# The third score tile of a step is issued behind the attend

**Profiler page.** The page is one execution under the profiler, slowest core; times in us unless marked ns, Lnnn a source line. Parts: engine busy times, 40 slices in busy tenths (PEclk is TensorE's granted clock), DMA queues, the critical chain, the costliest instruction groups (busy, mean ns, idle before and its releaser), DMA issues. The chain is left out here.

```text
span 3026.9 us, 71090 instructions
## 1 busy us (share of the span) xinstructions
PE 2661.2 (88%) x26258; PEld 1384.6 (46%) x26258; DVE 1978.9 (65%) x2256; ACT 1790.0 (59%) x3076; POOL 1725.3 (57%) x1146
## 2 busy tenths in 40 slices
PE   3698898989889998888998889899879999998889
PEld 1244444444444444444444444444345555554886
DVE  6776777767677776767767677777166555553434
ACT  1366666666666666666666666666636565664302
POOL 3366776767677777766677676777732332332230
PEclk7799999999999999999999999999989999999899
DMA  4000111000011000011000011101000000000442
GB/s 160 22 23 23 33 28 28 23 23 22 23 39 28 23 23 23 23 26 41 23 23 22 23 25 28 37 22 37 1 1 1 1 1 1 1 1 2 114 108 111
DMA packets 76685, 92.09 MB, mean 30 GB/s; under 512 B 14528, under 2 KB 47296, under 8 KB 75968
## 3 DMA queue, kind: packets, MB, share of 16 engines
q1 hardware_dynamic: 76352, 87.37, 11.0%
HBM read 28.33 MB, written 8.39 MB: 12 GB/s over the span
## 5 line engine op out<-in xcount | busy, mean ns | idle before, releaser
L437 POOL TENSOR_TENSOR pair_sum<-probs 128x1024 f32<-128x1024 f32 x512 | 1208.7, 2361 | 663.0 <-ACT probs L511 663.0
L511 ACT ACTIVATE probs<-ring_ps 128x512 f32<-128x512 f32 x2048 | 1133.1, 601 | 495.9 <-PE ring_ps L711 487.4
L855 DVE TENSOR_REDUCE part_max<-quad_ps 128x4 f32<-128x2048 f32 x512 | 1169.0, 2283 | 203.0 <-PE quad_ps L701 199.3
L711 PE MATMUL ring_ps<-q_stack,k_stack 97*128 97x256 f16 x4096 | 678.4, 278 | 115.4 <-DVE q_low L874 41.8
L723 PE MATMUL avs_ps<-probs,v_keys 128*32 128x256 f32 x8224 | 557.7, 389 | 1.9 <-POOL pair_sum L437 1.9
L711 PEld LDWEIGHTS ring_ps<-q_stack,k_stack 97*128 97x128 f16 x4096 | 286.7, 98 | 551.8 <-issue 189.4
L1158 POOL TENSOR_TENSOR prob_part<-prob,prob_part 128x1024 f16<-128x1024 f32 x64 | 136.1, 2126 | 385.4 <-ACT prob_part L1218 385.4
L728 PE MATMUL avs_ps<-pair_sum,ones 128*32 128x256 f32 x4112 | 319.3, 382 | 0.0
L723 PEld LDWEIGHTS avs_ps<-probs,v_keys 128*32 128x32 f32 x8224 | 215.8, 109 | 202.3 <-issue 93.5
L701 PE MATMUL quad_ps<-k_high,q_high 32*128 32x512 f16 x2048 | 208.1, 396 | 110.2 <-DVE part_max L855 71.7
L1304 PE MATMUL s_ps<-ks,qs 128*128 128x512 f16 x768 | 179.6, 384 | 14.0 <-DVE qs L1371 7.8
(11 more groups left out here) (249 smaller groups left out, 3780.9 us busy)
## 6 DMA issues: line engine op xcount, KB each, us to landing
q_stack<-q_high SPq DMA_DIRECT2D x256, 64.0 KB, 2.0
k_stack<-k_high SPq DMA_DIRECT2D x256, 64.0 KB, 2.0
style<-style_in SPq DMA_DIRECT2D x16, 1024.0 KB, 10.5
X<-x_in SPq DMA_DIRECT2D x8, 1024.0 KB, 15.8
q_stack<-q_low SPq DMA_DIRECT2D x128, 64.0 KB, 2.0
k_stack<-k_low SPq DMA_DIRECT2D x128, 64.0 KB, 2.0
out<-X SPq DMA_DIRECT2D x8, 1024.0 KB, 4.0
probs<-w_in SPq DMA_DIRECT2D x2, 1024.0 KB, 8.9
```

Of the source, the lines that this page charges most:

```text
L437: nc.gpsimd.tensor_tensor(pair_sum[step % 2][:], probs_of[:, :, 0:QUARTER], probs_of[:, :, QUARTER:2 * QUARTER], ALU.add).then_inc(add_don ...
L511: nc.scalar.activation(probs[step % 4][:, g, :], bank_of(s, step, g, is_last(u)), ACT.Exp, scale=HEAD_SCALE).then_inc(act_free, 1)
L711: last = nc.tensor.matmul(out[:, kb * QUARTER:(kb + 1) * QUARTER], k_stack[s][0:MAX_ROW + 1, g, j * P:(j + 1) * P], q_stack[s][0:MAX_ROW + ...
L855: nc.vector.reduce_max(part_max[:, :, i, half], quad_ps[:], AX.X).then_inc(quad_free, 1)
```

**Starting point.**

| what | before |
|---|---|
| median of 3 runs | 3028.52 us (3027.43 to 3036.12) |
| profiled execution: its own time, its span | 3029.33 us, 3026.9 us |
| busy TensorE (PE) | 2661.2 us, 88% |
| busy VectorE (DVE) | 1978.9 us, 65% |
| busy ScalarE (ACT) | 1790.0 us, 59% |
| busy GpSimd (POOL) | 1725.3 us, 57% |
| exponential of a score tile (L511), x2048 | mean 601 ns |
| maximum of a burst (L855), x512 | mean 2283 ns |

**Task.**

```python
qkv = jnp.einsum('oc,bcn->bon', w_qkv, h) + b_qkv[None, :, None]   # h: group norm of x
...
sim = jnp.einsum('bhdi,bhdj->bhij', q, k) * scale                  # 8 heads of 32 channels
attn = jax.nn.softmax(sim, axis=-1)
out = jnp.einsum('bhij,bhdj->bhid', attn, v)
...
out = jnp.einsum('oc,bcn->bon', w_out, out) + b_out[None, :, None]
```

**Change tried.** The loop over the score tiles ahead of the attend has two rounds in place of three; the third tile's call stands behind the attend, ahead of the fourth's. The order of the tiles in the ring and the lists of the other engines are the same.

```diff
-                        for g in range(3):
+                        for g in range(2):
                             scores(u, s, step, g)
                         attend_before(u, s, step)
+                        scores(u, s, step, 2)
                         scores(u, s, step, 3)
                         item = item_at(s, step, last)
```

**Outcome.** The kernel now needs 2.5% less time.

The changed kernel took 2958.15 us (median of 4 runs, 2954.55 to 2958.99) beside 3032.32 us for the kernel before in the same runs: a ratio of 0.9753, 95% interval 0.9732 to 0.9775, so 74 us faster. The profiled execution's span is 2956.6 us (3026.9 before).

What follows compares the result with a forecast made beforehand. The prediction took TensorE to set the pace in the multi-head layers, idling for q_low and k_low. Its sum was 3028.5 - 63 (waits hidden) + 30 (later copy), so about 2995 us, range 2970 to 3020.

Steps and rivals of the forecast that it cites:

- Faster, by hiding the wait for q_low and k_low: Steps after a Q or K item: ready attend work of some 1.6 us covers TensorE's 0.70 us wait; chance of faster 0.79.
- the fourth such step, 13, gains nothing: Step 13 of each half: the 0.70 us comes back as the next burst's wait for the maximum, which hangs on k_low.
- A gain of 0.70 us for each of the 90 steps, 63 us in all: Steps 10, 11 and 12 of each half: 6 x 0.70 = 4.2 us per unit, 63 us over 15 units.
- No gain counted anywhere else: All steps other than 10, 11 and 12: the forecast sum held no gain for them.
- 30 us given back through ScalarE's later copy of the attend's bank: Steps 1, 5 and 13: copy behind the third exponential delays inversion, maximum and burst; about 2 us per unit, 30 us.
- the 0.64 estimated: Loss through ScalarE's later copy, put in step 5: 0.64 us, somewhat less in the half with output items.
- the forecast gain of 33 us: Whole kernel: from 3028.5 us to about 2995 us, 63 us gained and 30 us given back.

**Why the prediction was right in its way and wrong in its size.**

Each half of a unit has 16 steps. A step has a burst of scores for the row maxima, four score tiles, the attend of an earlier step, and sometimes an item, a projection or small job that fills the next of three PSUM banks.

The main cause of the 74 us: in three steps behind a Q or K item (a projection) in each half, TensorE no longer waits for VectorE to empty the item's PSUM bank; the attend, ready long since, fills that time. These 90 steps went from 5.01 to 4.14 us, which is 78.1 us. With the new order in these steps alone the kernel took 2953.06 us beside 3024.45; with it in all other steps, 3039.81 us, where TensorE's clock fell besides. And with the old order kept, VectorE's 0.75 us operation on the bank left out and TensorE not waiting for it, they took 4.23 us. So it is the wait, and not the order as such.

**Faster, by hiding the wait for q_low and k_low (what VectorE makes of the Q and K banks) behind the attend: right.** So was the claim that the fourth such step, 13, gains nothing, as the next burst waits for a maximum that hangs on k_low: it took 4.17 to 4.18 us before and after, and the next burst's wait grew from 0.28 to 1.15 us.

**A gain of 0.70 us for each of the 90 steps, 63 us in all: mis-sized, 0.87 us and 78 us.** The 0.70 us is the idle time on the trace's row, counted from the end of the matmul ahead. But matmuls overlap: one takes 278 ns, and six in a row take 0.83 us, so the next one starts (0.83 - 0.278) / 5 = 0.11 us behind the last and not 0.28. A stalled tile loses the idle time and 0.17 us of overlap with it: 0.70 + 0.17 = 0.87.

**No gain counted anywhere else: wrong, some 17 us.** The sum put the other steps at nothing, but the same wait stood behind the output items, whose banks VectorE reads for the residual (X), and behind the T item, which turns the row maxima (neg_max). TensorE's waits of the kernel before, 200 to 2000 us, showed it:

```profile
PE ring_ps L711 <- DVE neg_max L867: 11.2, 27, 0.4
PE ring_ps L711 <- DVE X L892: 5.9, 14, 0.4
```

The second row is the wait behind the first output item (0.42 us). Behind the next ones no row is listed, as the idle time is only 0.14 and 0.09 us, and yet the three tiles took 1.10 to 1.15 us in place of 0.83. Steps 6 and 7 of the first half, behind the first two output items, gained 13.7 us; step 14, behind the T item, gained 3.6. The lost overlap also shows in the busy time of the score tiles, which fell by 43.1 us for the same matmuls: 15.6 us of that lie in the 90 steps, and most of the rest, again 0.17 us each, in other steps whose third tile had been held up. The Trainium skill, page "Perfetto Trace Analysis", section "Identifying the Most-Contended Engine", says that matmul busy time measures poorly how close TensorE is to its limit, since pipelined matmuls look smaller in the trace; the trace agrees, with those 43.1 us.

**Step 8's gain, behind another output item: returned at once.** Steps 8 and 9 of the first half took 10.10 us together before and 10.11 after. The Q item of step 9 waits for GpSimd's split of the normalised input, which ended 0.3 us ahead of it in both traces, 8.4 us behind the burst of step 8. The profile names an exponential of ScalarE that ended at nearly the same time; with ScalarE's copy put ahead in the changed kernel that exponential ended 0.3 us earlier, and the item began no earlier.

**30 us given back through ScalarE's later copy of the attend's bank: the sum near (24 us), by luck, as most of its places and causes were wrong.** Step 6 of the second half lost 0.56 us, near the 0.64 estimated (8.5 us in all), and with the copy put ahead of the third exponential that step fell from 4.39 to 3.61 us. In step 13 the copy cost nothing, as the inversion on VectorE waits for the maximum in any case. Behind step 1 it delayed the inversion, by 0.57 us in the second half; in the first half no later burst waited for that. In step 4 of the second half 0.27 us were lost (4.1 us in all): GpSimd's sum ends that much later, and a small copy on VectorE, begun behind the sum, ends with it. With ScalarE's copy put ahead, VectorE's small copy began before the sum and the step took 2.85 us, less than the 4.29 us of the kernel before. In step 5 of the first half another 0.27 us were lost (4.0 us in all): the output item waits 0.25 us for the second exponential, which ScalarE reaches later, and putting the copy ahead left that step as it was.

Another 7.3 us stand around the change from one unit to the next, and some 5 us of them are TensorE's clock. The last step of a unit and the first two of the next took 11.0 to 11.3 us together where the granted clock stayed at 2.4 GHz (8.6 us the last time), and 12.6 to 13.2 us where it fell to 1.2 GHz once. There were 12 such falls at the 15 changes of unit in the profiled execution before, and 15 in the one after; 5 us is an estimate, three falls at 1.6 us. Whether the new order brings more of them is not shown.

So three sizes missed on the same side: 15 us by the overlap, 17 us by the steps not counted, 6 us by what was given back. Together they are 38 of the 41 us between the forecast gain of 33 us and the measured 74.

**What to carry to other kernels.**

When an in-order engine stalls on a buffer and has work behind the stalled instruction that needs nothing new, put that work in front; the stall is then paid for by the rest of the step. To size a stall on TensorE, compare the time from start to start of the same group in a stalled and in a free step, not the idle time of the row: here the row showed 0.70 us of the 0.87 us lost. Look at every reader of the shared PSUM banks, since the change helps wherever the reader is late, and at each neighbouring wait, since a gain lasts only up to the next one.

**What the runs showed of the hardware.**

VectorE was held up by GpSimd's sums over data in SBUF. A copy of two numbers per partition took 0.15 us when it started 0.13 us ahead of GpSimd's sum and 1.94 us when it started 0.45 us behind it, and both then ended within 0.03 us of each other. The subtraction of 128x512 numbers that started 1.26 us into a sum took 0.75 us with one input in PSUM. With both inputs in SBUF it took 1.63 us and ended 0.55 us behind the sum; with both inputs in SBUF and no sum beside it, ahead of the units, it took 0.75 us. The Trainium skill, page "SBUF — State Buffer", section "Who interferes with whom", states that a VectorE instruction with two SBUF inputs contends with a GpSimd instruction that reads SBUF, that copies can contend too, and that the later one is blocked until the first is done; both measurements agree. In this kernel it decided whether one step in each unit took 2.85 or 4.56 us.

TensorE's clock fell inside this kernel. With the new order everywhere but in the three steps, it fell to 1.2 GHz in 11 of 15 steps that began with a wait of 1.65 us, and these took some 4.45 us in place of 2.85. In the changed kernel the same step, with the same wait ahead of it, kept 2.4 GHz in all 15 units.
